# Input transposes behind the scores, the second normalisation later, and two context sums in place of six, in a fused cross-attention and expert layer

### Which function is being tuned?

```python
x = x + tanh(g_xattn[0]) * xattn(layernorm(x), ctx, ctx, mask, Wq, bq, Wk, bk, Wv, bv, Wo, bo)
x = x + tanh(g_ffn[0]) * ffn(layernorm(x), W1, b1, W2, b2, Wr, br)
# xattn: scores = q k^T / 8, masked with -1e30, softmax, times v, times Wo, plus bo
# ffn: i = argmax(softmax(x Wr + br)); sum over experts of relu(x_i W1_i + b1_i) W2_i + b2_i
```

### What does the change do?

The three GpSimd additions of two context slices each become one of six, and the three of one slice become one of three; the semaphore counts follow. On VectorE, steps 0 and 1 of the second normalisation move from ahead of the copies of the second pair's transposed probabilities to behind the inverted sums of group 0, steps 5 and 6 move from group 0 to group 1, and choosing step 3 moves from group 2 to group 3. On TensorE the input transposes move from ahead of the products with the values to behind the scores of group 0.

```diff
             def sum_context(b):
 
                 pool.wait_ge(ld_ctx, 32 * b + 32)
-                for c in (0, 2, 4):
-                    g.tensor_tensor(ctx_buf[:, c:c + 2, :], ctx_buf[:, c:c + 2, :], ctx_buf[:, c + 6:c + 8, :], ALU.add
-                                    ).then_inc(half_summed, 1)
-                pool.wait_ge(half_summed, 3 * b + 3)
-                for c in range(3):
-                    g.tensor_tensor(ctx_buf[:, c + 9:c + 10, :], ctx_buf[:, c:c + 1, :], ctx_buf[:, c + 3:c + 4, :], ALU.add
-                                    ).then_inc(csum_ready, 1)
+                g.tensor_tensor(ctx_buf[:, 0:6, :], ctx_buf[:, 0:6, :], ctx_buf[:, 6:12, :], ALU.add
+                                ).then_inc(half_summed, 1)
+                pool.wait_ge(half_summed, b + 1)
+                g.tensor_tensor(ctx_buf[:, 9:12, :], ctx_buf[:, 0:3, :], ctx_buf[:, 3:6, :], ALU.add
+                                ).then_inc(csum_ready, 1)
...
             def sum_context(b):
 
-                dve.wait_ge(csum_ready, 3 * b + 3)
+                dve.wait_ge(csum_ready, b + 1)
...
                     if g == 3:
-                        for step in (4, 5):
+                        for step in (3, 4, 5):
                             choose(b - 1, step)
                     short_maxima(j + SUMS)
                     if g == 0:
                         normalise_x(b + 1)
                         for h in range(2):
                             keep_probT(p, h, (2 * j + h) % SLOTS)
-                        second_norm(b - 1, 0)
-                        second_norm(b - 1, 1)
...
-                    for step in ((2, 3, 4, 5, 6), (7, 8, 9, 10, 11), (), ())[g]:
+                    for step in ((0, 1, 2, 3, 4), (5, 6, 7, 8, 9, 10, 11), (), ())[g]:
                         second_norm(b - 1, step)
                     if g == 2:
-                        for step in range(4):
+                        for step in range(3):
                             choose(b - 1, step)
...
                     project_kv(nb, a + 1)
-                    if g == 0:
-                        input_transposes(b + 1)
...
                     two_scores(p + 4, (j + 4) % PAIRS, b + (j + 4) // PAIRS, nb, a + 1)
+                    if g == 0:
+                        input_transposes(b + 1)
                 output_projection(b)
```

### Where does the old version spend its time?

The page is one execution under the profiler, slowest core; times in us unless marked ns, Lnnn a source line. Parts: engine busy times, 40 slices in busy tenths (PEclk is TensorE's granted clock), DMA queues, the critical chain, the costliest instruction groups (busy, mean ns, idle before and its releaser), DMA issues.

```text
span 351.7 us, 10939 instructions
## 1 busy us (share of the span) xinstructions
PE 336.0 (96%) x2835; PEld 282.5 (80%) x2835; DVE 286.6 (81%) x1290; ACT 248.1 (71%) x908; POOL 196.8 (56%) x401
## 2 busy tenths in 40 slices
PE   8998999999999999999999999999999998989993
PEld 6776878787978797879787978797888776979992
DVE  4779977798888997898799879888898896886771
ACT  3787776588758875887688768866876675856671
POOL 7157454367637663765386548644865561336653
PEclk9999999999999999999999999999999999999999
DMA  6999202000300030003000300040004924223420
GB/s 196 244 347 302 102 2 93 3 3 1 125 0 0 0 123 0 0 0 123 0 0 0 123 0 0 0 138 0 0 0 162 399 94 135 66 76 101 131 67 15
DMA packets 21563, 27.88 MB, mean 79 GB/s; under 512 B 3649, under 2 KB 16789, under 8 KB 21536
## 3 DMA queue, kind: packets, MB, share of 16 engines
q1 hardware_dynamic: 19776, 23.85, 21.3%
q0 software_dynamic: 1504, 3.16, 2.5%
q10 hardware_dynamic: 256, 0.56, 0.5%
HBM read 19.00 MB, written 9.01 MB: 80 GB/s over the span
## 4 chain that ended last, share of the span: by engine, by line
PE 83%; DVE 4%; issue 3%; DMA 3%; POOL 3%; ACT 2%; POOLq 1%; DVEq 0%; ACTq 0%; SPq 0%
PE ps_kv L1379 20%; PE ps_o L1379 15%; PE ps_t L1509 11%; PE ps_w L1379 10%; PE ps_s L1379 10%; PE ps_q L1379 9%; PE ps_t L1379 5%; DMA out<-tile_out,tile_in 2%; POOL prob L438 1%; DMA tile_in<-sorted_rows 1%; ACT prob L581 1%; PE ps_s L1629 1%; DVE prob L877 1%; DMA nat<-in_x 1%; POOL ctx_buf L445 1%
## 5 line engine op out<-in xcount | busy, mean ns | idle before, releaser
L438 POOL TENSOR_SCALAR prob<-prob,row_inv 128x128 f32<-128x128 f32 (+1 forms) x256 | 106.9, 436 | 109.5 <-DVE row_inv L917 108.8
L581 ACT ACTIVATE prob<-prob,neg_max 128x128 f32<-128x128 f32 (+1 forms) x256 | 113.1, 451 | 20.5 <-DVE neg_max L877 20.3
L923 DVE COPY prob_T<-ps_t 128x384 f32<-128x384 f32 x123 | 63.0, 549 | 5.1 <-PE ps_t L1509 4.3
L877 DVE CUSTOM_DVE_ANT_0 prob<-ps_s,mask_now 128x128 f32<-128x128 f32 x206 | 57.4, 336 | 0.5 <-PE ps_s L1379 0.4
L1509 PE MATMUL ps_t<-ident,prob 128*128 128x128 f32 x384 | 54.3, 277 | 1.6 <-POOL prob L438 1.2
L1509 PEld LDWEIGHTS ps_t<-ident,prob 128*128 128x128 f32 x384 | 43.3, 141 | 14.2 <-issue 9.8
L1379 PE MATMUL ps_o<-prob_T,v_nat 128*64 128x256 f32 (+1 forms) x512 | 49.8, 333 | 0.6 <-ACT o_T L574 0.6
L581 ACT ACTIVATION_READ_ACCUMULATOR prob<-prob,neg_max 128x1 f32 x256 | 50.2, 196 | 0.0
L1379 PEld LDWEIGHTS ps_o<-prob_T,v_nat 128*64 128x64 f32 x512 | 31.8, 136 | 13.9 <-issue 3.4
L1379 PE MATMUL ps_s<-k_T,q_T 64*128 64x128 f32 (+1 forms) x412 | 41.7, 331 | 0.3 <-DVE q_T L1259 0.3
L524 POOL DMA_INDIRECT out<-tile_out,tile_in x23 | 23.5, 1023 | 29.4 <-DVE tile_out L1327 18.0
(11 more groups left out here) (207 smaller groups left out, 624.2 us busy)
## 6 DMA issues: line engine op xcount, KB each, us to landing
ctx_buf<-in_ctx SPq DMA_DIRECT2D x8, 768.0 KB
sorted_rows<-pad_rows SPq DMA_DIRECT2D x8, 642.5 KB, 4.4
tile_in<-sorted_rows SPq DMA_DIRECT2D x24, 128.5 KB, 2.0
packs<-in_L_ffn_W SPq DMA_DIRECT2D x1, 2048.0 KB
packs<-in_L_ffn_W SPq DMA_DIRECT2D x8, 256.0 KB
nat<-in_ctx SPq DMA_DIRECT2D x8, 128.0 KB, 3.1
nat<-in_x SPq DMA_DIRECT2D x1, 768.0 KB, 7.0
w_in<-in_L_xattn_Wk SPq DMA_DIRECT2D x2, 256.0 KB, 4.4
```

Source lines behind the costliest of these rows:

```text
L438: g.tensor_scalar(prob[:, slot, lo:hi], prob[:, slot, lo:hi], row_inv[:, slot, t:t + 1], 1.0, ALU.mult, ALU.mult).then_inc(prob_ready, 1)
L581: s.activation(prob[:, slot, lo:hi], prob[:, slot, lo:hi], ACT.Exp, bias=neg_max[:, slot, t:t + 1], scale=-1.0, accum_out=row_sum[:, slot, ...
L877: v.tensor_tensor_reduce(out=prob[:, slot, lo:hi], in0=scores, in1=mask_now[:, lo:hi], scale=-SCALE, scalar=FLOOR, op0=ALU.add, op1=ALU.mi ...
L923: v.tensor_copy(prob_T[:, slot % TSLOTS, :], ps_t[slot % 2][:, 0:W3]).then_inc(probT_kept, 1)
```

### How long did it take before?

| | before |
|---|---|
| median time | 354.53 us |
| profiled execution, time / span | 353.45 / 351.7 us |
| granted TensorE clock | 0.999 |
| busy share: PE / DVE / ACT / POOL | 96% / 81% / 71% / 56% |
| one loop turn, 128.0 to 163.0 us: PE / DVE / ACT / POOL busy | 34.76 / 30.63 / 26.57 / 21.40 us |
| POOL context sums of 256 elements (L445), of 128 elements (L449), 24 each | median 734 / 457 ns |
| DVE sum of the context (L1009), 8 | median 1056 ns |

### Did it help?

The edit cost 1.7% of the run time.

The changed kernel takes 359.71 us (median of 8 runs, 359.24 to 361.14), beside 353.65 us (8 runs) for the kernel before on the same chip. The ratio is 1.0172, 95% interval 1.0153 to 1.0192. That is 6.1 us more.

A forecast was written before the change was run, and what follows sets the result against it. TensorE was taken to bound the loop; 0.65 us later less 0.2 to 0.35 us gained left 0.3 to 0.45 us a turn, 1.8 to 2.7 us slower over six turns; forecast 355.9 us, range 353.2 to 357.8.

The forecast's parts named there:

- TensorE bounds the loop, and time is only lost where its order waits: Loop: TensorE is busy 34.76 us of a turn of about 35 us, so only waits in its order change the time.
- Steps 5 and 6 of the second normalisation cost 0.65 us in the second group (group 1): VectorE, second group: 0.65 us more delays the ps_q read and TensorE's projection; 0.3 to 0.45 us lost net a turn.
- The input transposes in the idle gap win 0.2 to 0.35 us a turn: TensorE after the first group's scores: 0.44 us of input transposes fall into the gap, gaining 0.2 to 0.35 us a turn.
- the 0.48 us that the step counted as lost: TensorE before the first group's end: 0.24 us idle, plus two matmuls taking 0.67 us where unhindered ones take 0.43.
- The choosing step costs 0.2 us ahead of nothing urgent: VectorE, fourth group: the choosing step moved there costs 0.2 us, with nothing urgent behind it.
- The merged context sums move nothing: GpSimd: merged sums save about 0.5 us a turn, but its next normalisation waits for VectorE, so no time changes.
- No later point gives it back: Third and fourth groups follow TensorE again, so the net 0.3 to 0.45 us lost in the second group stays lost.

### Why was the prediction wrong?

A turn of the loop is one batch; its work is cut into four groups, 0 to 3, and ps_q is the bank from which VectorE reads scores before TensorE projects q into it. The measured outcome: 353.65 us became 359.71 us, ratio 1.0172 (1.0153 to 1.0192), where 355.9 us had been forecast, in a range of 353.2 to 357.8. The direction was right and its first cause too; the size was not, and two steps failed. The main cause is VectorE's order of work, in two places, which makes TensorE wait in each of the six turns of the loop. With the two moves of VectorE's work (steps 5 and 6 of the second normalisation, and choosing step 3) put back, and the rest of the change kept, the kernel took 353.95 us, the same as before within its measurement (0.9994 to 1.0031).

**TensorE bounds the loop, and time is only lost where its order waits: right.** A turn went from 34.47 to 35.53 us, and the six turns from 207.17 to 213.27 us, which is the measured 6.1 us.

**Steps 5 and 6 of the second normalisation cost 0.65 us in the second group (group 1): right, and the larger of the two causes.** There VectorE ends its normalised rows and goes straight on to read the scores in ps_q, which the next projection overwrites. That projection starts 16.67 us into the turn after the change and 16.04 us before: 0.63 us. With these two steps moved alone in the kernel before, it took 358.24 us beside 353.35. With them put back in the changed kernel it took 357.68 us, and its later turns fell from 35.53 to 34.93 us. Part of the 0.65 us may be contention with GpSimd: the pairs of small operations of this normalisation that run while GpSimd normalises take 0.54 to 0.58 us, the pair ahead of it 0.32 us. That is read from the durations; no run took it apart.

**The input transposes in the idle gap win 0.2 to 0.35 us a turn: this step failed.** They won nothing: the first projection of group 1 starts 8.44 us into the turn, 8.45 before. The prediction set the 0.6 us of in_T, ScalarE's copy of the transposed input, against the 0.81 us of the six transposes of probabilities meant to cover it, and left out the ways to and from the copy. In the trace the input transposes end at 138.10 us, the copy runs from 138.14 to 138.74, and the projection begins at 138.98: 0.24 us behind the copy, and 0.22 us behind the covering transposes, which took 0.66 us. The idle 0.24 us of before became an idle 0.22 us with another name. The other half of the 0.48 us that the step counted as lost, two matmuls of 0.67 us where others take 0.43, did not move either: they take 0.67 us after the change. With only this part, the later steps 0 and 1 of the normalisation and the merged sums left of the change, the kernel took 353.95 us, no gain that can be measured, and there the copy was not the only hindrance. VectorE began its read of ps_q 7.72 us into the turn (7.68 before), though its scores were ready 0.43 us earlier, as it was busy with the normalisation; in four of the six turns the profile names this read as the end of the wait, in two the copy.

**The choosing step costs 0.2 us ahead of nothing urgent: this step failed, and is the second cause, 0.44 us a turn.** Its 0.17 us push the next operation but one, which writes the choice of expert (choice_b), to 0.12 us behind the start of GpSimd's last residual addition. Before, choice_b ran just ahead of that addition, in 174 ns in all eight batches. Now it takes 629 to 637 ns in each of the six turns, until the addition is over, and 174 ns in the last batch, where the two do not meet. The maxima and the copy of transposed probabilities behind it are late, and TensorE's products of probabilities and values are interrupted. That it is the meeting and not the step is shown by two runs: with the step put back the kernel took 357.47 us, and with the step left in place but the addition made to wait for choice_b it took 357.44 us, both 2.2 to 2.3 us under the changed kernel.

The Trainium skill, "SBUF — State Buffer", section "Who interferes with whom", states that a DVE (VectorE) instruction with two SBUF inputs contends with a GpSimd instruction that reads SBUF, since its second input comes through an interface that the two engines share. The trace agrees: choice_b reads two tiles in SBUF, the addition reads SBUF too, and 0.17 us became 0.64 us, ending with the addition.

**The merged context sums move nothing: right.** With the six small additions put back in the changed kernel it took 359.88 us.

**No later point gives it back: right, but a later point took 0.44 us more.** The sum should have been 0 gained, 0.63 lost in group 1 and 0.44 lost in group 3: 1.07 us a turn, 6.4 us, against 6.1 measured; the second turn of the kernel before was 0.34 us longer than its others, which is the difference. The prediction had 0.3 to 0.45 us a turn, 1.8 to 2.7 us, and its 355.9 us stood only 1.4 us over the 354.53 us it began from, below its own sum.

What stays open is small. By the medians the two parts put back one at a time gave back 2.0 and 2.2 us, together about 5.8. In the profiled executions the six turns of the loop fell by 2.8 us with steps 5 and 6 back, by 2.2 us with the choosing step back and by 5.4 us with both, so some 0.4 us is left between the sum and the whole. Steps 5 and 6 back gave less than six times 0.63 us, as the first two turns were 35.21 and 35.44 us long beside 34.93: VectorE's group 0 was fuller, and in the second turn a pair of small operations and the next one took 0.77 and 0.43 us beside GpSimd, 0.58 and 0.16 us in the changed kernel. The kernel before has the same in its second turn. Why that turn alone meets GpSimd so is open. Moved alone in the kernel before, these steps cost 4.9 us and not 3.8: beside the new wait ahead of group 2 the wait ahead of group 1 was 0.34 us (0.62 us in the first turn) and not 0.24, and why was not isolated.

### What carries over to other kernels?

When a bank must be read by one engine before the bounding engine may write it again, all that stands ahead of that read in the reader's order counts, however idle the reader is on average: here VectorE was busy 81% of the time and 0.65 us more at one place cost 0.63 us. Moving work into a gap of the bounding engine pays only if what that work feeds is not what the next instruction needs, and if what ended the gap also comes earlier; add the way to the consumer and back to the time of the copy. And before a small operation is moved, look at what the other engine that shares its memory path does at the new time.

### What had not been expected of the hardware

A VectorE operation on 128x16 elements that takes 174 ns took 629 to 637 ns when it began 0.12 us after a GpSimd addition of 727 ns. The profile counts the held time as busy time of VectorE and names no wait for it; only the duration tells. So a row whose median is far over its minimum (here 174/630/637 ns) is worth a look at what ran beside it. The other way round, GpSimd's addition kept its 0.73 us in every kernel.
